# Asking for the experts' results inside their block, and holding VectorE's first split behind the first gather

## The chip, the cores and the metric

The kernel runs on one core of one Trainium2 chip, as one program in one launch. The metric is the device time of an execution in microseconds (us). Before the change it was 2298.77 us, the median of three runs (2298.0 to 2299.25). The execution that the profiler recorded took 2295.68 us, of which 2294.0 us lie between its first and its last instruction; all durations below come from that one execution.

## The reference, cut to what matters

The reference is one layer of a perceiver on 32 x 64 latent tokens of 256 features: cross-attention to a context, a selective state-space block, and a mixture of experts, each added to the tokens. The change lies in the last of the three:

```python
def _L0_ffn_ref(x, router_w, router_b, w1, b1, w2, b2):      # x: 2048 normalized tokens x 256
    probs = softmax(x @ router_w.T + router_b)                # 8 experts
    topk_w, topk_idx = top_k(probs, 2); topk_w /= topk_w.sum(-1)
    h = gelu(einsum('td,efd->tef', x, w1) + b1)               # 1024 hidden features
    y = einsum('tef,edf->ted', h, w2) + b2
    return sum over the two chosen experts of topk_w * y
```

## The kernel before

The kernel is a chain of blocks (`nc.Block()`). A block holds one instruction list for each engine, and at its end every engine drains and meets the others; GpSimd (POOL) collects the arrivals and then releases all. What an engine does in the next block starts after that.

**Routing.** `route` sorts the 4096 pairs of token and chosen expert (2048 tokens, two experts each) into slots by expert. 256 slots make a block of work (`SLOTS`), which belongs to one expert; there are 23 of them (`BLOCKS`), with two tiles of 128 rows each (`ST`). The normalized tokens lie in the DRAM buffer `d.rows`. For each slot, `row_in` says which row of it is to be read and `row_out` to which row of the DRAM buffer `d.results` its output goes, so that the two results of each token lie at known rows.

**Experts.** `experts` runs the 23 blocks of work, with all buffers doubled (`par` is the parity):
- SP loads the two weight matrices of the block's expert (`load_weights`, L1777 on, two transfers of 1 MB) into `w1` and `w2`. These are four slices of `s.xs`, a buffer of 32 KB on each partition that the state-space block has left. It waits until the weights of two blocks before have been split. The first load is issued in `route`.
- POOL issues indirect transfers, two for each block of work: the gathers of rows (`gather`, L1849 to 1853) ahead of the block's matmuls and the stores of results (`store`, L1855 to 1858) behind them. It makes their descriptors itself.
- ScalarE (ACT) rounds the weights to `w1_hi` and `w2_hi`. VectorE (DVE) subtracts them from the weights to get `w1_lo` and `w2_lo` (`split_w1` and `split_w2`, the groups `w_lo` of L1882 and L1890 in the profile). Rows and hidden values are split in the same way, and TensorE (PE) makes three products for each matrix product.
- PE turns the gathered rows around first (`turn`, group `turned`, L1972), ACT and DVE split them (`x_hi` L1936, `x_lo` L1895), and PE multiplies by `w1` (`up`, L1987) and `w2` (`down`, L2001). DVE adds the second bias (`y_out`, L1922).

At the block's start DVE chooses the row numbers of the first two blocks of work (`choose_rows_in`, L1899), waits for the biases and splits the first `w1` as soon as ACT has rounded it (L1925 to 1930). POOL waits for both choices, and then issues the four gathers (L1869 to 1871). At the end POOL waits for the last `y_out`, issues the two last stores, and waits until the stores of both parities have landed (L1873 to 1876). Then the block ends on all engines.

**Combining.** `combine` is a block of its own. SP asks for all results in four groups of 1 MB (L2021), into four buffers `fetched` that stand in the memory that the experts' buffers have left. DVE waits for a group and adds its two results for each token, times their weights, to `x_tok`: eight instructions for a group, 32 in all (L2041). SP stores each finished group in four transfers (L2027) and waits for the last to land.

Functions that the change touches, with the lines of the profile:

Of the kernel before, what the change touches and what calls it, by code (L numbers as in the profile page):

```python
# [12 lines left out]
F32 = mybir.dt.float32  # L13
# [5 lines left out]
P = 128  # L19
BATCH, LATENTS, DIM = 32, 64, 256  # L20
KEYS = 1601
TOK = BATCH * LATENTS
# [68 lines left out]
GT = TT // LN_GROUPS  # L91
# [1694 lines left out]
def experts(nc, d, s):  # L1786

    with ExitStack() as ctx:
# [3 lines left out]
        def sem(name):  # L1792
            return ctx.enter_context(nc.semaphore(name))
# [17 lines left out]
        down = [ctx.enter_context(nc.psum_tensor(f"down{i}", [P, BANK], F32)) for i in range(ST)]  # L1811
        rows_in = [sb(f"rows_in{i}", [P, ST], U32) for i in range(2)]
        rows_out = [sb(f"rows_out{i}", [P, ST], U32) for i in range(2)]
        rows_in_chosen = sem("rows_in_chosen")
        biases_loaded, w_loaded = s.biases_loaded, s.w_loaded
        rows_loaded = [sem(f"rows_loaded{i}") for i in range(2)]
        y_stored = [sem(f"y_stored{i}") for i in range(2)]
# [13 lines left out]
        @block.sync  # L1831
        def _(sp):
            def load(j, par, more):
                if isinstance(j, int) and j == 0:
                    return

                at_least(sp, w1_split, j - 1)
                at_least(sp, w2_split, j - 1)
                load_weights(sp, d, s, j, par)

            each_block(sp, load)

        def is_block(j):

# [2 lines left out]
        @block.gpsimd  # L1847
        def _(pool):
            def gather(j, par):  # L1849
                for t in range(ST):  # L1850
                    nc.gpsimd.indirect_dma_start(rows[par][:, t, :], None, d.rows,
                                                 bass.IndirectOffsetOnAxis(rows_in[par][:, t:t + 1], 0)) \
                        .then_inc(rows_loaded[par], 16)

            def store(j, par):  # L1855
                for t in range(ST):
                    nc.gpsimd.indirect_dma_start(d.results, bass.IndirectOffsetOnAxis(rows_out[par][:, t:t + 1], 0),
                                                 y[par][:, t, :], None).then_inc(y_stored[par], 16)

            def beside(j, par, more):  # L1860
                if is_block(j + 2):
                    pool.wait_ge(rows_in_chosen, j + 3)
                    pool.wait_ge(rows_turned, j + 1)
                    gather(j + 2, par)
                if not isinstance(j, int) or j > 0:
                    pool.wait_ge(y_done, j * ST)
                    store(j - 1, 1 - par)

            pool.wait_ge(rows_in_chosen, 2)  # L1869
            gather(0, 0)  # L1870
            gather(1, 1)
            each_block(pool, beside)
            pool.wait_ge(y_done, BLOCKS * ST)  # L1873
            store(BLOCKS - 1, (BLOCKS - 1) % 2)
            for par in range(2):
                pool.wait_ge(y_stored[par], 16 * ST * ((BLOCKS + 1 - par) // 2))

        @block.vector
        def _(dve):
            def split_w1(j, par):  # L1880
                dve.wait_ge(w1_hi_done, j + 1)
                nc.vector.tensor_tensor(w1_lo[par][:, :, :], w1[par], w1_hi[par][:, :, :].bitcast(F32),  # L1882
                                        ALU.subtract).then_inc(w1_split, 1)
                e = dve.value_load(s.block_expert[0:1, bass.ds(j, 1)], min_val=0, max_val=EXPERTS - 1)
                nc.vector.tensor_copy(b1[par][:, :], b1_all[:, bass.ds(e, 1), :].rearrange("p a k -> p (a k)")) \
                    .then_inc(b1_chosen, 1)

            def split_w2(j, par):
                dve.wait_ge(w2_hi_done, j + 1)
                nc.vector.tensor_tensor(w2_lo[par][:, :, :], w2[par], w2_hi[par][:, :, :].bitcast(F32),  # L1890
                                        ALU.subtract).then_inc(w2_split, 1)

            def split_rows(j, par):
                dve.wait_ge(x_hi_done, j + 1)
                nc.vector.tensor_tensor(x_lo[par][:, :, :], turned[:, :].rearrange("p (k n) -> p k n", k=KD),  # L1895
                                        x_hi[par][:, :, :].bitcast(F32), ALU.subtract).then_inc(x_split, 1)

            def choose_rows_in(j, par):
                nc.vector.tensor_copy(rows_in[par][:, :], s.row_in[:, bass.ds(j * ST, ST)]).then_inc(rows_in_chosen, 1)  # L1899

            def compute(j, par, more):
                if is_block(j + 2):
                    choose_rows_in(j + 2, par)
                split_w2(j, par)
                for q in range(QUARTERS):
                    dve.wait_ge(gelu_done, (j * QUARTERS + q + 1) * FQ)
                    part = slice(q * FQ, (q + 1) * FQ)
                    nc.vector.tensor_copy(h_hi[:, part, :], hidden[:, part, :]).then_inc(h_hi_done, 1)
                    dve.wait_ge(h_hi_done, j * QUARTERS + q + 1)
                    nc.vector.tensor_tensor(h_lo[:, part, :], hidden[:, part, :], h_hi[:, part, :].bitcast(F32),  # L1910
                                            ALU.subtract).then_inc(h_split, 1)
                    if more and q == 0:
                        split_w1(j + 1, 1 - par)
                if more:
                    split_rows(j + 1, 1 - par)
                e = dve.value_load(s.block_expert[0:1, bass.ds(j, 1)], min_val=0, max_val=EXPERTS - 1)
                at_least(dve, y_stored[par], (j - par) // 2 * 16 * ST if isinstance(j, int) else (j - par) * (8 * ST))

                nc.vector.tensor_copy(rows_out[par][:, :], s.row_out[:, bass.ds(j * ST, ST)])
                for t in range(ST):  # L1920
                    dve.wait_ge(down_done, j * ST + t + 1)
                    nc.vector.tensor_tensor(y[par][:, t:t + 1, :], down[t][:, 0:DIM].rearrange("p (a n) -> p a n", a=1),  # L1922
                                            b2_all[:, bass.ds(e, 1), :], ALU.add).then_inc(y_done, 1)

            choose_rows_in(0, 0)  # L1925
            choose_rows_in(1, 1)
            dve.wait_ge(biases_loaded, 32)
            split_w1(0, 0)
            split_rows(0, 0)
            each_block(dve, compute)  # L1930
# [79 lines left out]
def combine(nc, d, s):  # L2010

    with ExitStack() as ctx:  # L2012
        fetched = [ctx.enter_context(nc.sbuf_tensor(f"fetched{g}", [P, GT, 2, DIM], F32)) for g in range(LN_GROUPS)]
        added = ctx.enter_context(nc.semaphore("c_added"))
        block = ctx.enter_context(nc.Block())
        results = d.results[0:2 * TOK, :].rearrange("(t p) n -> p t n", p=P)

        @block.sync
        def _(sp):
            for g in range(LN_GROUPS):  # L2020
                sp.dma_start(fetched[g][:, :, :, :].rearrange("p t i n -> p (t i) n"),  # L2021
                             results[:, 2 * g * GT:2 * (g + 1) * GT, :]) \
                    .then_inc(s.group_loaded[g], 16)
            for g in range(LN_GROUPS):
                sp.wait_ge(added, 2 * GT * (g + 1))
                for i in range(TILE_STEPS):
                    sp.dma_start(d.out.rearrange("(b t i) n -> i b t n", b=BATCH, i=TILE_STEPS)[i]  # L2027
                                 [:, g * GT:(g + 1) * GT, :],
                                 s.x_tok[BATCH * i:BATCH * (i + 1), g * GT:(g + 1) * GT, :]).then_inc(s.stored, 16)
            sp.wait_ge(s.stored, 16 * TILE_STEPS * LN_GROUPS)  # L2030

        @block.vector
        def _(dve):
            for g in range(LN_GROUPS):
                dve.wait_ge(s.group_loaded[g], RESULTS_LOADED)
                for i in range(2):
                    if i > 0:
                        dve.wait_ge(added, 2 * GT * g + GT)
                    for t in range(GT):
                        x = s.x_tok[:, g * GT + t, :]  # L2040
                        nc.vector.scalar_tensor_tensor(x, fetched[g][:, t, i, :],  # L2041
                                                       s.weight[:, i, g * GT + t:g * GT + t + 1], x,
                                                       ALU.mult, ALU.add).then_inc(added, 1)


def perceiver(nc, d):
    with ExitStack() as ctx:
# [29 lines left out]
        with ExitStack() as inner:  # L2077
# [31 lines left out]
            s.biases_loaded = inner.enter_context(nc.semaphore("biases_loaded"))  # L2109
            s.w_loaded = [inner.enter_context(nc.semaphore(f"w_loaded{i}")) for i in range(2)]  # L2110
            route(nc, d, s, xn, logits_bank)
            experts(nc, d, s)
        combine(nc, d, s)


# [51 lines left out]
```

## Time and profile before

| | us |
|---|---|
| median of three runs | 2298.77 |
| the profiled execution | 2295.68 |
| its span, first to last instruction | 2294.0 |
| the experts' block: first instruction (weights rounded by ACT) | at 1967.38 |
| last `y_out` of the experts on DVE begins | at 2258.49 |
| first fetch of results issued by SP | at 2271.19 |
| first addition of results on DVE begins | at 2276.76 |

Times are us from the span's start. Engines: PE is TensorE's matmuls, DVE VectorE, ACT ScalarE, POOL GpSimd, SP the engine that issues most transfers. A name with a q (POOLq, SPq) is that engine's sequencer: its waits, branches, drains and semaphore instructions, and, for SP, the issue of transfers. A row of the timeline gives start, duration, engine, line, operation, output <- inputs, and in brackets how long the engine sat idle before and what ended it. Rows of one line of the kernel give the count, the shortest, median and longest duration in ns, and the first and last start. The transfer of data runs beside the engines, and "to landing" is the time from the issue of a transfer to its last semaphore count.

### The profile page before, as it was taken

How to read it: one execution, taken by the hardware profiler on the slowest of the kernel's cores; microseconds unless marked ns; L12 is line 12 of the kernel's file. 1: busy time of each engine (PE TensorE's matmuls, PEld its weight loads, DVE VectorE, ACT ScalarE, POOL GpSimd, SP SyncE). 2: the span in 40 equal slices, each digit the busy share in tenths (PEclk: the TensorE clock that was granted, in tenths of full speed). 3: DMA queues.
4: the chain of work that ended last, by engine and by line, in shares of the span. 5: the costliest groups of instructions: out<-in, count | busy, mean ns of one | idle time of the engine just before them, and what ended most of it. 6: DMA issues, size and time to landing. Idle time of an engine off the chain costs nothing. (4 is left out here: it accounts for less than half of the span.)

```text
span 2294.0 us, 65086 instructions
## 1 busy us (share of the span) xinstructions
PE 2110.6 (92%) x28676; PEld 1741.3 (76%) x28676; DVE 1426.7 (62%) x2619; ACT 1241.0 (54%) x1680; POOL 764.7 (33%) x571
## 2 busy tenths in 40 slices
PE   6999999999999999999999999789599997699993
PEld 4888889999999999999988988644132337599993
DVE  4655555555555555555555554446788875688885
ACT  2355555555555555555555554258799981365551
POOL 2223222222222222222222220000799962265551
PEclk8999999999999999999999999899899998799997
DMA  3111111111111111111111110214874531666663
GB/s 100 38 47 42 40 48 42 40 48 42 40 48 43 40 48 42 40 48 42 40 48 43 40 41 7 66 48 145 239 176 138 146 84 44 222 216 210 218 230 124
DMA packets 131138, 195.41 MB, mean 85 GB/s; under 512 B 18116, under 2 KB 109252, under 8 KB 130696
## 3 DMA queue, kind: packets, MB, share of 16 engines
q1 hardware_dynamic: 121832, 174.98, 25.4%
q0 software_dynamic: 4416, 12.06, 1.6%
q8 instruction: 226, 3.70, 0.7%
q10 hardware_dynamic: 4608, 4.20, 0.5%
q14 instruction: 56, 0.46, 0.1%
HBM read 159.61 MB, written 31.59 MB: 83 GB/s over the span
## 5 line engine op out<-in xcount | busy, mean ns | idle before, releaser
L543 DVE TENSOR_REDUCE max_part<-work 128x1 f32<-128x384 f32 (+1 forms) x1024 | 534.8, 569 | 179.7 <-PE work L671 156.3
L606 ACT ACTIVATE probs<-scores 128x1024 f32<-128x1024 f32 (+1 forms) x416 | 423.6, 1026 | 333.1 <-PE scores L696 321.8
L497 POOL TENSOR_TENSOR ctx_lo<-ctx_whole,ctx_hi 128x768 fp32r<-128x768 f32 (+1 forms) x128 | 231.2, 1807 | 1025.3 <-DVE ctx_hi L526 1013.6
L538 DVE SCALAR_TENSOR_TENSOR keys_lo<-work,bk,keys_hi 128x384 fp32r<-128x384 f32 (+1 forms) x256 | 162.5, 635 | 329.3 <-ACT keys_hi L585 329.3
L1307 POOL TENSOR_TENSOR decay<-steps_in,xn 128x1024 f32<-128x1024 f32 x126 | 243.7, 1970 | 132.3 <-POOLq L915 115.0
L690 PE MATMUL scores<-q_hi,keys_hi 64*128 64x256 f32 (+1 forms) x1664 | 253.2, 283 | 2.0 <-issue 1.3
L690 PE MATMUL scores<-q_hi,keys_lo 64*128 64x256 f32 (+1 forms) x1664 | 249.2, 278 | 1.1 <-issue 1.0
L690 PE MATMUL scores<-q_lo,keys_hi 64*128 64x256 f32 (+1 forms) x1664 | 249.0, 277 | 0.7 <-issue 0.7
L661 PE MATMUL work<-wv_hi,ctx_hi 128*128 128x256 f32 (+1 forms) x832 | 244.3, 294 | 0.2
L661 PE MATMUL work<-wv_hi,ctx_lo 128*128 128x256 f32 (+1 forms) x832 | 234.6, 282 | 0.0
L661 PE MATMUL work<-wv_lo,ctx_hi 128*128 128x256 f32 (+1 forms) x832 | 234.4, 282 | 0.0
L585 ACT ACTIVATE keys_hi<-work,bk 128x384 fp32r<-128x384 f32 (+1 forms) x256 | 152.5, 596 | 143.6 <-PE work L651 143.6
L671 PE MATMUL work<-keys_hi,q_hi 64*128 64x384 f32 (+1 forms) x1024 | 217.3, 387 | 9.6 <-POOL q_lo L488 6.5
L710 PE MATMUL acc<-probs,values 128*17 128x64 f32 x13312 | 207.5, 219 | 7.4 <-issue 7.3
L710 PEld LDWEIGHTS acc<-probs,values 128*17 128x17 f32 x13312 | 188.9, 98 | 22.2 <-issue 9.7
L595 ACT COPY values<-work 128x512 f32<-128x512 f32 (+2 forms) x256 | 123.2, 481 | 125.6 <-PE work L661 116.0
L1428 PE MATMUL state<-steps_in,b_diag 64*128 64x512 f32 x512 | 147.4, 655 | 43.8 <-DVE state L1371 30.3
L661 PEld LDWEIGHTS work<-wv_hi,ctx_hi 128*128 128x128 f32 (+1 forms) x832 | 154.8, 186 | 30.5 <-DVE max_part L543 20.2
L690 PEld LDWEIGHTS scores<-q_hi,keys_lo 64*128 64x128 f32 (+1 forms) x1664 | 171.8, 181 | 4.5 <-issue 1.1
L696 PE MATMUL scores<-shifts,ones_row 64*128 64x512 f32 (+1 forms) x832 | 174.3, 391 | 0.6 <-issue 0.4
L690 PEld LDWEIGHTS scores<-q_hi,keys_hi 64*128 64x128 f32 (+1 forms) x1664 | 169.2, 181 | 7.2 <-ACT probs L606 2.0
L1371 DVE TENSOR_TENSOR state<-decay,state 128x1024 f32<-128x1024 f32 x126 | 154.6, 1227 | 31.5 <-ACT h L1325 16.7
(233 smaller groups left out, 4604.2 us busy)
## 6 DMA issues: line engine op xcount, KB each, us to landing
xs<-in_w_T SPq DMA_DIRECT2D x46, 1024.0 KB, 7.8
ctx_whole<-in_ctx_T SPq DMA_DIRECT2D x96, 384.0 KB, 3.3
steps_in<-scratch_results SPq DMA_DIRECT2D x256, 128.0 KB, 2.7
ctx_whole<-in_ctx_T SPq DMA_DIRECT2D x32, 449.0 KB, 3.4
scratch_results<-steps SPq DMA_DIRECT2D x16, 512.0 KB, 2.6
scratch_mixed<-mixed ACTq DMA_DIRECT2D x32, 128.0 KB, 3.2
scratch_z<-z SPq DMA_DIRECT2D x16, 256.0 KB, 3.7
zg<-scratch_z SPq DMA_DIRECT2D x16, 256.0 KB, 3.4
```

The costliest lines, as they stand in the source:

```text
L497: nc.gpsimd.tensor_tensor(ctx_lo[c][:, :, 0:n], s.ctx_whole[c % 2][:, :, 0:n], ctx_hi[c][:, :, 0:n].bitcast(F32), ALU.subtract).then_inc(l ...
L538: nc.vector.scalar_tensor_tensor(keys_lo[par][:, m, start:start + n], bank[:, 0:n], s.bk[:, m:m + 1], keys_hi[par][:, m, start:start + n]. ...
L543: nc.vector.reduce_max(max_part[par][:, place(pair), c:c + 1], bank[:, 0:CHUNKS[c][1]], AX) \
L585: nc.scalar.activation(keys_hi[par][:, m, start:start + n], bank[:, 0:n], ACT.Identity, bias=s.bk[:, m:m + 1]).then_inc(keys_hi_made, 1)
L606: nc.scalar.activation(probs[n % PROBS][0:rows, :], scores[slot][0:rows, :], ACT.Exp, scale=1.0 / HD ** 0.5).then_inc(exp_done, 1)
L661: last = nc.tensor.matmul(bank[0:rows, i * DIM:(i + 1) * DIM], x[c][:, k, at:at + rows], w[:, k, :], start=(n == 0), stop=(n == len(parts) ...
L671: last = nc.tensor.matmul(bank[:, 0:even(size)], q_hi[par][side(g), g // 2, at:at + P], keys_hi[par][side(g), g // 2, start:start + even(s ...
L690: last = nc.tensor.matmul(bank[0:rows, at:at + GCOLS], k[par][side(g), m, start:start + rows], q[par][side(g), m, :], start=(m == 0 and n ...
L696: last = nc.tensor.matmul(bank[0:rows, h * BANK:(h + 1) * BANK], ones[side(h), 0:rows], shifts[side(h), :], start=False, stop=True, skip_g ...
L710: last = nc.tensor.matmul(acc[32 * j:32 * j + VW, par * DIM + mixed_column(g):par * DIM + mixed_column(g) + LATENTS], s.values[par][0:rows ...
L1307: nc.gpsimd.tensor_tensor(decay[u % DS][:, :, 0:n], steps_in[t % LOADS][:, 0:1, 0:n].to_broadcast([P, 2, n]), a_rep[:, 2 * i:2 * i + 2, 0: ...
L1371: nc.vector.tensor_tensor(state[i][:, :, :], decay[u % DS][:, :, :], state[i][:, :, :], ALU.mult) \
```

## The change

Three things are changed. First, SP asks for the results in the experts' block, behind its last load of weights; it waits there until all weights are split and all stores of both parities have landed, which POOL waited for before. Second, the buffers `fetched` become the four slices of `s.xs`, which are `w1` and `w2` until then; so `combine` moves into the scope in which `s.xs` lives. Third, POOL issues the two gathers of the first block of work when the first choice of rows is made, then counts up a new semaphore `first_rows_asked`, and only then waits for the second choice; DVE waits for that semaphore ahead of its first `split_w1`.

```diff
@@ experts
-        rows_in_chosen = sem("rows_in_chosen")
+        rows_in_chosen, first_rows_asked = sem("rows_in_chosen"), sem("first_rows_asked")
...
             each_block(sp, load)
+            sp.wait_ge(w1_split, BLOCKS)
+            sp.wait_ge(w2_split, BLOCKS)
+            for par in range(2):
+                sp.wait_ge(y_stored[par], 16 * ST * ((BLOCKS + 1 - par) // 2))
+            results = d.results[0:2 * TOK, :].rearrange("(t p) n -> p t n", p=P)
+            for g in range(LN_GROUPS):
+                sp.dma_start(s.fetched[g].rearrange("p t i n -> p (t i) n"), results[:, 2 * g * GT:2 * (g + 1) * GT, :]) \
+                    .then_inc(s.group_loaded[g], 16)
...
+            pool.wait_ge(rows_in_chosen, 1)
+            gather(0, 0)
+            pool.sem_inc(first_rows_asked, 1)
             pool.wait_ge(rows_in_chosen, 2)
-            gather(0, 0)
             gather(1, 1)
             each_block(pool, beside)
             pool.wait_ge(y_done, BLOCKS * ST)
             store(BLOCKS - 1, (BLOCKS - 1) % 2)
-            for par in range(2):
-                pool.wait_ge(y_stored[par], 16 * ST * ((BLOCKS + 1 - par) // 2))
...
             dve.wait_ge(biases_loaded, 32)
+            dve.wait_ge(first_rows_asked, 1)
             split_w1(0, 0)
@@ combine
-        fetched = [ctx.enter_context(nc.sbuf_tensor(f"fetched{g}", [P, GT, 2, DIM], F32)) for g in range(LN_GROUPS)]
+        fetched = s.fetched
...
-            for g in range(LN_GROUPS):
-                sp.dma_start(fetched[g][:, :, :, :].rearrange("p t i n -> p (t i) n"),
-                             results[:, 2 * g * GT:2 * (g + 1) * GT, :]) \
-                    .then_inc(s.group_loaded[g], 16)
@@ perceiver
+            s.fetched = [s.xs[:, g, :].rearrange("p (t i n) -> p t i n", t=GT, i=2) for g in range(LN_GROUPS)]
             experts(nc, d, s)
-        combine(nc, d, s)
+            combine(nc, d, s)
```

## Rows read from the trace of the kernel before

**Rows 1.** The page: busy time, share of the span and instructions of each engine.
```profile
PE 2110.6 (92%) x28676; PEld 1741.3 (76%) x28676; DVE 1426.7 (62%) x2619; ACT 1241.0 (54%) x1680; POOL 764.7 (33%) x571
```
**Rows 2.** The chain that ended last, in order of time: start, duration, what.
```profile
2271.19 5.54 DMA fetched<-scratch_results
2276.76 1.68 DVE x_tok L2041 x4
...
2289.22 0.79 DVE x_tok L2041 x2
```
**Rows 3.** Windows of the end: length, busy time of each engine, PE clock, DMA share, GB/s.
```profile
2261.80:2263.20 1.40, 0.00 (x0) 0.00 (x0) 0.00 (x0) 0.00 (x0) 0.00 (x0) 1.00 0.27 94
2263.20:2271.15 7.95, 0.00 (x0) 0.00 (x0) 0.00 (x0) 0.00 (x0) 0.00 (x0) 0.50 0.00 0
2271.15:2276.75 5.60, 0.00 (x0) 0.00 (x0) 0.00 (x0) 0.00 (x0) 0.00 (x0) 0.50 0.73 235
2276.75:2290.05 13.30, 0.00 (x0) 0.00 (x0) 13.11 (x32) 0.00 (x0) 0.00 (x0) 0.50 1.00 335
2290.05:2294.00 3.95, 0.00 (x0) 0.00 (x0) 0.00 (x0) 0.00 (x0) 0.00 (x0) 0.50 0.52 133
```
**Rows 4.** Timeline of the end, POOL's last store and SP's fetches.
```profile
2260.79 0.97 POOL L1857 DMA_INDIRECT scratch_results<-y_out,rows_out  x1 [0.30 <-issue]
...
2271.19 5.64 SPq L2021 DMA_DIRECT2D fetched<-scratch_results  x4
```
**Rows 5.** Instructions of the experts' block end, L1788: count, durations in ns, starts.
```profile
L1788 SPq DRAIN  x1: 127/127/127, 2228.2 to 2228.2; - x1
...
L1788 POOLq COMPARE_BRANCH  x1: 33/33/33, 2263.2 to 2263.2; - x1
L1788 POOLq DRAIN  x1: 7578/7578/7578, 2263.4 to 2263.4; - x1
```
**Rows 6.** Time to landing of the stores (L1857), then of the fetches (L2021).
```profile
DMA to landing us min/median/max: 2.4/6.2/7.2
...
L2021 SPq DMA_DIRECT2D fetched<-scratch_results x4: 372/1080/2969, 2271.2 to 2273.9; - x4
...
DMA to landing us min/median/max: 5.5/9.2/11.3
```
**Rows 7.** Another POOL drain (L106), and POOL's timeline of that block.
```profile
L106 POOLq DRAIN  x3: 307/351/8221, 2.2 to 1899.8; - x3
...
1897.03 10.97 POOL L1502 TENSOR_TENSOR x_tok<-x_tok,win 128x256 f32<-128x256 f32 x16 [19.11 <-POOLq L1225]
```
**Rows 8.** POOL's wait behind its last stores (L1876), and the first of these two stores.
```profile
L1876 POOLq EVENT_SEMAPHORE  x1: 17/17/17, 2259.3 to 2259.3; - x1
...
2259.52 0.97 POOL L1857 DMA_INDIRECT scratch_results<-y_out,rows_out  x1 [6.92 <-DVE y_out L1922]
```
**Rows 9.** Timeline of the experts' start, DVE and POOL.
```profile
1967.40 0.24 DVE L1899 COPY rows_in<-row_in 128x2 uint32<-128x2 uint32 x2 [0.30 <-PEq L1547]
1969.38 2.29 DVE L1882 TENSOR_TENSOR w_lo<-xs,w_hi 128x2048 fp32r<-128x2048 f32 x1 [1.74 <-ACT w_hi L1941]
...
1968.12 1.14 POOL L1851 DMA_INDIRECT rows<-scratch_rows,rows_in  x1 [23.52 <-DVE rows_in L1899]
1969.57 2.93 POOL L1851 DMA_INDIRECT rows<-scratch_rows,rows_in  x1 [0.31 <-issue]
1972.81 0.95 POOL L1851 DMA_INDIRECT rows<-scratch_rows,rows_in  x1 [0.30 <-issue]
```
**Rows 10.** Timeline of the experts' start, PE.
```profile
1977.07 1.12 PE L1972 MATMUL turned<-ident,rows 128*128 128x128 f32 x4 [11.57 <-DMA rows<-scratch_rows,rows_in]
1979.68 0.55 PE L1987 MATMUL up<-x_hi,w_hi 128*128 128x256 f32 x1 [1.49 <-DVE x_lo L1895]
```
**Rows 11.** Windows of the experts' first block of work, columns as in rows 3.
```profile
1980.00:1984.00 4.00, 4.00 (x23) 4.00 (x23) 1.80 (x1) 1.33 (x2) 3.57 (x2) 0.58 0.20 38
1984.00:1990.00 6.00, 5.06 (x44) 4.86 (x42) 4.47 (x7) 6.00 (x11) 0.00 (x0) 1.00 0.99 352
```

More of the change, by code:

```diff
@@ L2012, in combine @@
     with ExitStack() as ctx:
-        fetched = [ctx.enter_context(nc.sbuf_tensor(f"fetched{g}", [P, GT, 2, DIM], F32)) for g in range(LN_GROUPS)]
+        fetched = s.fetched
         added = ctx.enter_context(nc.semaphore("c_added"))
         block = ctx.enter_context(nc.Block())
-        results = d.results[0:2 * TOK, :].rearrange("(t p) n -> p t n", p=P)
         @block.sync
         def _(sp):
-            for g in range(LN_GROUPS):
-                sp.dma_start(fetched[g][:, :, :, :].rearrange("p t i n -> p (t i) n"),
-                             results[:, 2 * g * GT:2 * (g + 1) * GT, :]) \
-                    .then_inc(s.group_loaded[g], 16)
             for g in range(LN_GROUPS):
```

## The prediction, made before the changed kernel was run

> **What bounds the kernel now.** I read the page first: PE is busy for 92% of the span [rows 1], and nothing in the diff touches its work. So the change can only shorten stretches in which PE stands still, and both of its halves lie at the edge of such a stretch.
>
> The chain of waits comes next. It ends in the fetch of the results, 5.54 us, and then DVE's additions [rows 2], and it can be followed back no further than the fetch's issue at 2271.19. The windows show why [rows 3]. From 2263.20 to 2271.15 no engine is busy and no DMA engine moves a byte: 7.95 us. The rows of the block's end name it [rows 5]: POOL passes its wait for the last stores at 2263.2, begins a drain at 2263.4, and this drain takes 7.578 us. It ends at 2270.95; the barrier follows, and SP's first fetch at 2271.19, so 0.24 us later. The fetch lands 5.54 us later, DVE adds for 13.30 us without a stall, and the last stores take 3.95 us [rows 2, 3].
>
> At the other edge, the timelines of the start [rows 9, 10]: POOL's second gather takes 2.93 us where the third takes 0.95. It begins 0.19 us after DVE's first w_lo and ends 0.83 us after it (1972.50 against 1971.67). PE's first turn waits for these rows, idle for 11.57 us until 1977.07.
>
> **The end of the experts' block.** The waits on the stores move from POOL to SP. The last store is issued at 2260.79 and lands 2.4 us later [rows 4, 6], at 2263.2. SP's other three waits are met earlier: the splits of weights end before the last products, and the last store is the last to land. So SP issues at about 2263.3 instead of 2271.19, and the first group lands 5.54 us later, at 2268.85. SP's queue holds nothing else: its last weights were loaded before its drain at 2228.2 [rows 5]. Its four issues take 5.64 us [rows 4], until 2268.95, and its own drain 0.127 us [rows 5]; so SP reaches the barrier at about 2269.1.
>
> What is late next is POOL's drain, since DVE can't enter the combining block before the barrier. POOL no longer waits ahead of it, so its sequencer reaches the drain at about 2259.3, where its last wait stands now [rows 8]. What those 7.578 us are, no row shows: POOL's last store was over at 2261.76 and all had landed at 2263.2. I bound it from both sides. If the time is counted from when the engine is done with its stores, the drain ends at 2261.76 + 7.58 = 2269.35. If it hangs on the landing of the last store or on something else behind that store, it ends where it ends now, at 2270.95. If it were counted from the sequencer's arrival it would end at 2266.9, and SP's 2269.1 would set the barrier. From the drain's end to SP's first instruction behind the barrier it was 0.24 us, and DVE's first instruction needs about as long: 0.30 us passed at the start of the experts' block [rows 9]. So DVE's first addition begins between 2269.4 and 2271.25, against 2276.76. The gain is 5.5 to 7.4 us; I take 6.3, between the two readings of the drain, as the rows favour neither.
>
> Behind that nothing grows. The four fetches last until 2263.3 + 14.0 = 2277.3 (the last is issued 2.7 us after the first and takes 11.3 us to land [rows 6]). DVE needs a new group every 3.3 us, so it reaches the fourth at 2279.3 at the earliest, 2.0 us after it landed. The 13.30 us of additions and 3.95 us of last stores [rows 3] move as they are. The fetch writes into the weights' memory instead of buffers of its own: same sizes, same lists of descriptors, no cost that I can name.
>
> A rule bears on the drain. The store's row ends at 2261.76, and the next POOL instruction starts 0.30 us after the one before wherever two gathers or stores follow each other [rows 4, 9]. The Trainium skill (Perfetto Trace Analysis, section DMA Instruction — SWDGE (GPSIMD)) says that such a row ends when the last processor of GpSimd has written its descriptors, and that the instruction's program completes only afterwards. By it the drain could be waiting for the rest of the last store, which ends at the same time whoever waits: a gain of 5.5 us, 2293.3 us. By the 0.30 us there is no such rest, and the drain's 7.58 us would be its own: a gain of 7.1 us or more, 2291.7 us.
>
> **The first gather.** The edit wants gather two done before DVE's w_lo begins. I don't think that it does this. A drain row and a wait row show that POOL's sequencer runs ahead of its engine. A drain of 8.221 us began at 1899.8, while the sixteen instructions that precede it in POOL's list ran until 1908.0 [rows 7]. And the wait that stands behind both last stores was passed at 2259.3, before the first of them began at 2259.52 [rows 8]. The new count is a sequencer instruction of the same kind, behind two gathers. It will be raised when they are handed over, at about 1967.6, and not when they are done. DVE does not want to begin before 1969.38, when ACT has rounded w1, so its new wait is met and costs nothing; what is queued behind it (the split, the bias copy, the rows' split) keeps its place. Waiting for one choice instead of two lets POOL start at most half of 0.24 us earlier [rows 9]; gather two then begins at 1969.45, still behind 1969.38, and is stretched as before. My value is zero. Bounds: below, if the count did come after gather two, w_lo would begin near 1970.5 and end at 1972.8, far ahead of 1979.68, where PE first uses it [rows 10]; so no loss. Above, 2.93 - 0.95 = 1.98 us, if it works in full.
>
> A second rule bears on that upper bound. Gather two was issued by 1972.50 and PE got its rows at 1977.07, 4.57 us later; the last store at the end, with no other traffic, landed 1.43 us after its row's end [rows 4, 6, 9, 10]. In between lie the loads of 2 MB of weights. The Trainium skill (DMA: Bandwidth & Descriptors, section SWDGE vs HWDGE vs iDMA) says that a DMA engine takes turns between its queues and switches at packet boundaries. By it gather two would not have to wait for the weights, and all of 1.98 us would be won if the edit works. The trace disagrees by 3.1 us, so some of it may be lost in the same queue.
>
> **The sum.** Profiled execution: 2295.68 us, which is 2294.0 of span and 1.68 around it. Less 6.3: 2289.4. The median of the runs lies 3.09 us above the profiled one, for which I correct: 2298.77 - 6.3 = 2292.5 us.
>
> **The rivals.**
> - *The gather works too.* If the count is raised behind gather two, rows come up to 1.98 us earlier, and the whole train of 23 blocks moves with PE. For it: only PE's first turn waits there, with 11.57 us of idle time [rows 10]. Against it: rows 7 and 8. PE also ran its first products at the lower of its two clock levels (mean grant 0.58 from 1980 to 1984, 1.00 after that [rows 11]); if the clock rises when it does now, half of the lead is lost. Worth 0 to 2.0, say 1.5: 2291.0 us.
> - *The drain lasts as long as there is traffic.* If POOL's drain looks at the DMA engines, the fetches that now run beside it hold it until they end: 2277.3 + 0.3 = 2277.6 for DVE, 0.8 us later than now, 2299.6 us. For it: the only long drain without visible work follows indirect transfers. Against it: the drain of 7.58 us began when all traffic had ended [rows 3, 5].
> - *The same mechanism, and slower.* If the 7.58 us are counted from the last packet of any queue, DVE begins at 2277.3 + 7.6 + 0.3 = 2285.2, 8.4 us later than now: 2307.2 us. It decides as soon as the drain can't start its count while SP's fetch runs. For it: before, the drain's row began 0.2 us after the last landing. Against it: that start was set by POOL's own wait, which met the landing.
>
> **How the numbers follow.** A measurement of this kernel can tell about 0.2%, 4.6 us, from no change. Forecast, 0.68: 2291.4 to 2293.3 by the bounds of the drain, and 2290.5 to 2294.3 with the scatter of the runs (0.8 below and 0.5 above their median). Gather works too, 0.14. Traffic holds the drain, no change, 0.12. Slower by the drain, 0.06. Of the first two, 0.04 falls to "same", since 5.5 is only 0.9 above 4.6. So faster 0.78, same 0.16, slower 0.06. The range goes from 2289.4 (gain 7.4 and the gather's 2.0) to 2294.6.
>
> **What would show it.** Right: SP's fetch within 0.2 us of the landing of the last store; POOL's drain row starting near 2259.3 on the old scale; DVE's first addition 8.6 to 10.5 us after the last store's issue (16.0 before); L1882's first row still 1.7 us after DVE's choices, gather two still near 2.9 us, PE's first turn 9.7 us after DVE's first choice. Wrong: a gather two of about 1 us (the first rival), or a drain that ends behind the last fetch (the others).

## The result, and the profile after

The changed kernel took 2290.07 us (median of seven runs, 2288.45 to 2296.54), the kernel before 2299.25 us beside it (seven runs, 2298.0 to 2301.17). The ratio is 0.9966 with a 95% interval of 0.9954 to 0.9978: 7.8 us faster, between 5.1 and 10.6. One execution of a kernel below (2391.01 us, of e9) lies far above the others of its kernel and is left out of that kernel's numbers. The profiled execution took 2290.02 us with a span of 2288.3 us, so 5.7 us less than the one of before.

The two profiled spans differ in three stretches. DVE's first choice of rows came at 1968.58 us, 1.18 later than before; nothing ahead of it was changed, and in the kernels below, where that code is the same too, it came between 1965.47 and 1972.41. From this choice to the start of the last `y_out` it took 291.70 us (291.43 before). From the issue of POOL's last store to the end of the span it took 26.07 us, against 33.17 before. So the end gained 7.10 us, and 1.18 + 0.27 of that were given back by stretches that the change did not speed up. I therefore count from these two marks below: "+c" is time after DVE's first choice of rows, "+s" is time after the issue of POOL's last store.

In the rows of the kernel after, line numbers have moved by up to 10, and the fetched results go by the name `xs`, as they lie in its slices.

The page's first part, of the kernel after (busy time, share of the span, instructions), which answers [rows 1]:

```profile
PE 2113.9 (92%) x28676; PEld 1743.3 (76%) x28676; DVE 1425.3 (62%) x2619; ACT 1241.1 (54%) x1680; POOL 764.9 (33%) x571
```

Instructions of the experts' block end of the kernel after, L1788, with durations in ns and starts; it answers [rows 5]:

```profile
L1788 POOLq EVENT_SEMAPHORE  x2: 17/17/17, 2270.8 to 2270.9; - x2
...
L1788 POOLq DRAIN  x1: 10065/10065/10065, 2260.7 to 2260.7; - x1
L1788 SPq DRAIN  x1: 123/123/123, 2270.4 to 2270.4; - x1
...
L1788 DVEq EVENT_SEMAPHORE  x1: 21/21/21, 2271.0 to 2271.0; - x1
```

Timeline of the end of the kernel after (start, duration, engine, line, operation; in brackets the idle time before and what ended it), which answers [rows 4]:

```profile
2260.96 0.97 POOL L1865 DMA_INDIRECT scratch_results<-y_out,rows_out  x1 [7.12 <-DVE y_out L1930]
2262.24 0.97 POOL L1865 DMA_INDIRECT scratch_results<-y_out,rows_out  x1 [0.30 <-issue]
...
2264.78 5.61 SPq L1848 DMA_DIRECT2D xs<-scratch_results  x4
...
2271.09 13.25 DVE L2045 SCALAR_TENSOR_TENSOR x_tok<-xs,weight,x_tok 128x256 f32<-128x256 f32 x32 [10.40 <-PEq L1788]
```

Read the two fences together. SP asks for the results at 2264.78, 2.54 us after the last store's issue (10.40 before). POOL's drain row now begins at 2260.7, ahead of both stores, and lasts 10.065 us, to 2270.8. The last store's row ends at 2263.21; from there to the drain's end it is 7.59 us, where the drain alone took 7.578 before. SP's own drain begins at 2270.4, so the two arrive almost together. DVE adds 0.29 us after POOL's drain, at +s 8.85 (15.96 before).

Windows of the end of the kernel after: length, busy time of PE, PE's weight loads, DVE, ACT and POOL with the number of instructions, PE clock, DMA share, GB/s; they answer [rows 3]:

```profile
2263.25:2271.05 7.80, 0.00 (x0) 0.00 (x0) 0.00 (x0) 0.00 (x0) 0.00 (x0) 0.61 0.68 221
2271.05:2284.38 13.33, 0.00 (x0) 0.00 (x0) 13.11 (x32) 0.00 (x0) 0.00 (x0) 0.50 1.00 313
2284.38:2288.30 3.92, 0.00 (x0) 0.00 (x0) 0.00 (x0) 0.00 (x0) 0.00 (x0) 0.50 0.51 134
```

The 7.95 us in which nothing moved and the 5.60 us of the first fetch [rows 3] have become one stretch of 7.80 us, in which the fetch runs beside the drain (221 GB/s over the whole stretch). The additions and the last stores are as long as they were.

Timeline of the experts' start of the kernel after, and the row of the new count (L1879); they answer [rows 9, 10]:

```profile
1968.58 0.24 DVE L1907 COPY rows_in<-row_in 128x2 uint32<-128x2 uint32 x2 [0.30 <-PEq L1547]
1970.58 2.29 DVE L1890 TENSOR_TENSOR w_lo<-xs,w_hi 128x2048 fp32r<-128x2048 f32 x1 [1.76 <-ACT w_hi L1950]
...
1969.30 1.14 POOL L1859 DMA_INDIRECT rows<-scratch_rows,rows_in  x1 [23.53 <-DVE rows_in L1907]
1970.75 2.95 POOL L1859 DMA_INDIRECT rows<-scratch_rows,rows_in  x1 [0.31 <-issue]
...
1978.19 1.11 PE L1981 MATMUL turned<-ident,rows 128*128 128x128 f32 x4 [11.51 <-DMA rows<-scratch_rows,rows_in]
```
```profile
L1879 POOLq EVENT_SEMAPHORE  x1: 17/17/17, 1969.5 to 1969.5; - x1
```

The count was raised at 1969.5, while gather one was still running (1969.30 to 1970.44) and 1.2 us before gather two began. What DVE's split waits for is ACT, as before; gather two takes 2.95 us, as before; PE turns the rows at +c 9.61 (9.67 before). This half of the change is in the code and does nothing.

### The profile page after: what moved, and what is told of

It reads as the page before. It is cut to its first block and busy times, and to the rows that moved or that the text cites. A ratio compares the mean times of both kernels' runs of the same rounds, so it can differ in the third digit from the quotient of the medians.

```text
span 2288.3 us, 65087 instructions
## 1 busy us (share of the span) xinstructions
PE 2113.9 (92%) x28676; PEld 1743.3 (76%) x28676; DVE 1425.3 (62%) x2619; ACT 1241.1 (54%) x1680; POOL 764.9 (33%) x571
```

## The experiments

Eleven kernels, in three groups that each shared their runs of the kernel before: 2299.04 us for e1, e2, e5 and e6; 2297.36 us for e3, e4, e7 and e8; 2297.28 us for e9, e10 and e11. A ratio is to the kernel before of the same group.

### e1 and e2: each half alone

e1 is the changed kernel without the count and its wait; e2 is the kernel before with only these two, the gather's half of the diff.

```diff
# e1, against the kernel after
-            pool.wait_ge(rows_in_chosen, 1)
-            gather(0, 0)
-            pool.sem_inc(first_rows_asked, 1)
             pool.wait_ge(rows_in_chosen, 2)
+            gather(0, 0)
             gather(1, 1)
...
-            dve.wait_ge(first_rows_asked, 1)
```

> The changed kernel without its gather half: POOL waits for both choices again, and VectorE's first split waits for nothing new. Theory (all of the gain is the end of the experts' block; the new count is raised ahead of the gather's work and holds nothing back): the same as the changed kernel, about 7 us under the kernel before, with the first addition 8.8 to 8.9 us after the issue of the last store, gather two near 2.9 us and PE's first turn 9.7 us after VectorE's first choice. Rival (the gather half gives a part of the measured 9 us): 1 us or more above the changed kernel.

> The kernel before with the gather half alone. Theory: no change, within 1 us of the kernel before; the first addition 16.0 us after the last store's issue, as before; gather two near 2.9 us. Rival (the gather half works): 1 to 2 us under the kernel before, gather two near 1 us, PE's first turn 1 to 2 us earlier after VectorE's first choice than 9.7 us.

e1 took 2291.4 us, ratio 0.9966 [0.9953, 0.9979], the same as the whole change, and its first addition is at +s 8.85. e2 took 2299.16 us, ratio 0.9997 [0.9988, 1.0006]; its gather two takes 2.96 us and PE turns at +c 9.45. The fetch is the gain. The gather's half is worth nothing that can be seen: its interval leaves room for 2.8 us at most, and its rows show no change.

### e5 and e6: the two things that the fetch's half does

The move takes a wait away from ahead of POOL's drain, and it puts the fetch beside the drain. e5 gives POOL its wait back and leaves the fetch with SP; e6 moves the wait to SP and leaves the fetch behind the barrier.

```diff
# e5, against the kernel after: behind POOL's last store
+            for par in range(2):
+                pool.wait_ge(y_stored[par], 16 * ST * ((BLOCKS + 1 - par) // 2))
# e6, against the kernel before: the same two lines from POOL's end to SP's
+            for par in range(2):
+                sp.wait_ge(y_stored[par], 16 * ST * ((BLOCKS + 1 - par) // 2))
...
-            for par in range(2):
-                pool.wait_ge(y_stored[par], 16 * ST * ((BLOCKS + 1 - par) // 2))
```

> The changed kernel, but POOL waits for the last stores to land as well, as before the change. Theory (POOL's drain costs 7.6 us of its own, counted from when POOL has nothing left to do): the drain begins at the landing again, 1.6 us later than POOL's last store ends, lasts 7.6 us, and the first addition comes 10.4 us after the last store's issue instead of 8.85: 1.6 us above the changed kernel. Rival (the drain is over at a fixed time behind the last store, whoever waits): 8.85 us again, and the drain's row shortened to about 6 us.

> The kernel before, but the waits on the last stores stand on SP and not on POOL; the fetch stays in the combining block. Theory (two separate gains: 1.6 us as the drain starts earlier, 5.5 us as the fetch runs beside it): the fetch is issued 8.8 us and the first addition begins 14.4 us after the last store's issue, against 16.0: 1.6 us under the kernel before. Rival (only the fetch's place matters): no change, 16.0 us.

e5: 2292.72 us, ratio 0.9974 [0.9963, 0.9986]. Its block end, L1788, columns as above:

```profile
L1788 POOLq DRAIN  x1: 7578/7578/7578, 2268.0 to 2268.0; - x1
L1788 SPq DRAIN  x1: 123/123/123, 2273.7 to 2273.7; - x1
...
L1788 DVEq EVENT_SEMAPHORE  x1: 21/21/21, 2275.8 to 2275.8; - x1
```

Behind its wait the drain takes 7.578 us again, to the nanosecond the value of before, although SP's fetches now run beside it. It ends at +s 10.17; SP has been at the barrier for 1.7 us by then. The first addition is at +s 10.46.

e6: 2296.02 us, ratio 0.9990 [0.9981, 1.0]. Its block end, L1788, and the timeline of SP and DVE:

```profile
L1788 POOLq DRAIN  x1: 10068/10068/10068, 2262.9 to 2262.9; - x1
```
```profile
2273.19 5.73 SPq L2021 DMA_DIRECT2D fetched<-scratch_results  x4
...
2278.79 13.26 DVE L2041 SCALAR_TENSOR_TENSOR x_tok<-fetched,weight,x_tok 128x256 f32<-128x256 f32 x32 [15.95 <-DMA fetched<-scratch_results]
```

The drain's row is the long one again, and it ends at +s 8.56 without any fetch beside it. The first addition is at +s 14.40. So the 7.11 us of the end split into 1.56 for the drain that no longer waits for the landing (e6: 15.96 to 14.40) and 5.50 for the fetch beside it (e5: 15.96 to 10.46). Their sum is 7.06.

### e7: a drain halfway

What are the 7.58 us? If POOL pays them for the indirect transfers that it has issued, an earlier drain takes some of them away from the end. e7 drains POOL once, behind the store of block 10, where 50 of the 92 transfers are issued.

```diff
# e7, against the kernel after: in POOL's list
                     store(j - 1, 1 - par)
+                if j == 11:
+                    pool.drain()
```

> The changed kernel with one more drain on POOL, in the twelfth block of work, when 50 of its 92 indirect transfers have been issued. If a drain behind indirect transfers has a fixed price, both drains take 7.6 us behind the end of the transfer before them. If the price goes by the transfers since the last drain, the one midway takes about 4.1 us and the last about 3.5. If it is paid once, the last one is short. The time should move by less than 1 us in the first case, and by up to 4 us to the better in the second.

One run: 2291.72 us. The two drains of e7 (L1877 is the new one, L1788 the block's end), and POOL's timeline around the new one:

```profile
L1788 POOLq DRAIN  x1: 5971/5971/5971, 2262.5 to 2262.5; - x1
L1788 SPq DRAIN  x1: 124/124/124, 2272.4 to 2272.4; - x1
```
```profile
L1877 POOLq DRAIN  x1: 14035/14035/14035, 2119.3 to 2119.3; - x1
```
```profile
2126.26 1.16 POOL L1865 DMA_INDIRECT scratch_results<-y_out,rows_out  x1 [0.31 <-issue]
2134.10 1.43 POOL L1859 DMA_INDIRECT rows<-scratch_rows,rows_in  x1 [6.69 <-issue]
```

The drain at the end is over at +s 4.46, 3.49 us after the row of the last store (0.97 us), where it was 7.59. 42 transfers lie behind the midway drain: 3.49 / 42 = 0.083 us for each, and 7.58 / 92 = 0.082. The price goes by what POOL has done since its last drain, and not by the last store, which is the same in both. These two points alone don't tell the transfers from the time since then, as the transfers come evenly over the block. An earlier drain of POOL does, one behind arithmetic and no indirect transfer (kernel after, POOL's last work and L408):

```profile
1385.09 1.04 POOL L488 TENSOR_TENSOR q_lo<-q_part_lo,head_mask 128x512 fp32r<-128x512 f32 x1
```
```profile
L408 POOLq DRAIN  x1: 2139/2139/2139, 1384.1 to 1384.1; - x1
```

POOL had not drained since 2.2 us, so for 1382 us, and yet this drain ended within 0.1 us of the end of POOL's work, as did the three others up to the experts' block. So time alone costs nothing, and the price belongs to the indirect transfers; what it counts of them stays open, as they are all alike. The midway drain itself does not fit: it ended at 2133.31, 5.89 us after the row of its last store, where 50 transfers would give 4.1. DVE was at work beside it, but no run separates that, so its 1.8 us stay open.

The time at the end hardly moved: the first addition is at +s 8.75, 0.10 us earlier. SP's row says why. Its four issues keep SP until 2272.4, which is +s 8.35, and the barrier waits for SP as well.

### e3, e4 and e9: the gather, and the weights ahead of it

e3 counts with an instruction of POOL's engine (a fill of the new buffer `asked`, one value on each partition), so that the count can't come before gather two is done. e4 leaves the count alone, and SP asks for the second block's weights only when the first rows have landed. e9 has e3's count, and SP waits for it too, ahead of the same weights.

```diff
# e3 and e9, against the kernel after: in POOL's list
-            pool.sem_inc(first_rows_asked, 1)
+            nc.gpsimd.memset(asked[:, :], 0.0).then_inc(first_rows_asked, 1)
# e4: in SP's load(), ahead of load_weights
+                if j == 1:
+                    sp.wait_ge(rows_loaded[0], 16 * ST)
# e9: in the same place, and e3's line
+                if j == 1:
+                    sp.wait_ge(first_rows_asked, 1)
```

> The changed kernel, but the new count is raised by a small instruction of POOL's engine (a fill of one element on each partition) that stands behind the two gathers, and not by its sequencer. So VectorE's split really waits. Theory (w_lo stretches gather two, and in the changed kernel the count came too early): gather two takes about 1 us instead of 2.95 and ends 3.1 us after VectorE's first choice instead of 5.1; w_lo begins near 3.4 us instead of 2.0. If the rows' packets take turns with the weights' on the DMA engines, PE's first turn comes 7.6 us after the choice instead of 9.6, and up to 2 us are gained. If they wait for the weights to land, it stays near 9.5 us and nothing is gained. Rival for the whole: gather two stays near 2.9 us, so that something other than VectorE stretches it.

> The changed kernel, but SP asks for the weights of the second block of work only when the first rows have landed. Theory (the first rows queue behind 2 MB of weights): gather two still ends 5.1 us after VectorE's first choice, and lands 1.4 us later; PE's first turn comes at 6.6 us instead of 9.6. Of these 3 us a part is given back in the second block of work, since its weights land near 15.5 us and ACT would round them from 14.3 us on: 1.5 to 3 us under the changed kernel. Rival (the rows land late for another reason): PE's first turn stays near 9.6 us, and the kernel is no faster or slower by the late weights.

> The changed kernel with the count raised by POOL's engine behind the two gathers, and SP waiting for the same count before it asks for the second block's weights. So the rows' descriptors are there before the weights' are. Theory (gather two was held back first by VectorE and then by 2 MB of weights in the same DMA engines): gather two takes 1 us, the rows land about 1.5 us after it, and PE's first turn comes 4.6 to 5.1 us after VectorE's first choice, against 9.6 in the changed kernel, 8.0 with the count alone, 7.0 with the weights held until the rows land. The weights land near 12.2 us, before ScalarE wants them at 12.7, so that nothing is given back there; a part is lost if PE's clock rises no earlier. 3 to 4.6 us under the changed kernel at the last output. Rival (one of the two covers the other): PE's first turn at 7 us or later.

Timeline of the start of e3 (POOL, DVE, PE), then of e4 (SP, PE, ACT), then of e9 (POOL, DVE, SP, PE, ACT):

```profile
1971.01 0.96 POOL L1860 DMA_INDIRECT rows<-scratch_rows,rows_in  x1 [0.31 <-issue]
1971.95 0.13 POOL L1880 MEMSET asked<- 128x1 f32 x1
1972.27 3.01 POOL L1860 DMA_INDIRECT rows<-scratch_rows,rows_in  x1 [0.19 <-issue]
...
1972.17 2.29 DVE L1891 TENSOR_TENSOR w_lo<-xs,w_hi 128x2048 fp32r<-128x2048 f32 x1 [3.09 <-POOL asked L1880]
...
1976.85 1.11 PE L1982 MATMUL turned<-ident,rows 128*128 128x128 f32 x4 [9.90 <-DMA rows<-scratch_rows,rows_in]
```
```profile
1978.61 0.38 SPq L1780 DMA_DIRECT2D xs<-in_w_T  x1
...
1977.89 1.11 PE L1983 MATMUL turned<-ident,rows 128*128 128x128 f32 x4 [8.92 <-DMA rows<-scratch_rows,rows_in]
...
1986.62 1.90 ACT L1952 CAST w_hi<-xs 128x2048 fp32r<-128x2048 f32 x1 [1.00 <-DMA xs<-in_w_T]
```
```profile
1967.63 0.95 POOL L1862 DMA_INDIRECT rows<-scratch_rows,rows_in  x1 [0.31 <-issue]
1968.58 0.12 POOL L1882 MEMSET asked<- 128x1 f32 x1
...
1968.79 2.29 DVE L1893 TENSOR_TENSOR w_lo<-xs,w_hi 128x2048 fp32r<-128x2048 f32 x1 [3.08 <-POOL asked L1882]
...
1969.47 0.38 SPq L1780 DMA_DIRECT2D xs<-in_w_T  x1
...
1970.43 1.12 PE L1984 MATMUL turned<-ident,rows 128*128 128x128 f32 x4 [6.86 <-DMA rows<-scratch_rows,rows_in]
...
1978.35 1.91 ACT L1953 CAST w_hi<-xs 128x2048 fp32r<-128x2048 f32 x1 [0.18 <-DMA xs<-in_w_T]
```

In e3 DVE's split is released by the new instruction, gather two takes 0.96 us instead of 2.95, and the stretched gather is the third one, for which nobody waits yet. PE turns at +c 8.00 (9.61 in the kernel after), and the first `y_out` begins at +c 25.34 (26.82). In time this is not resolved: 2291.15 us, ratio 0.9968 [0.9956, 0.9981]. Nor is it at the last `y_out`, +c 289.96: kernels that leave the start alone have it between 290.41 and 291.80.

In e4 PE turns at +c 7.02, 2.6 us earlier. Gather two is as slow as ever, but its rows are with PE 1.90 us after it is done, where it was 4.49 in the kernel after (1973.70 to 1978.19). The weights come late instead: ACT waits 1.00 us for them. The first `y_out` begins at +c 25.34 as well, the last at 290.51, inside the scatter; 2290.45 us, ratio 0.9963 [0.9949, 0.9978]. Of the 1.5 to 3 us that were expected, neither the time nor the last `y_out` shows anything.

e9 has both gains and nearly nothing of the loss, as SP asks 4.00 us after the choice instead of 7.74. PE turns at +c 4.96, ACT waits 0.18 us, the first `y_out` is at +c 22.47 and the last at 286.79, well outside the scatter. 2284.75 us (median of five, 2282.02 to 2288.48), ratio 0.9949 [0.9936, 0.9962].

### e8, e10 and e11: without the barrier

The next wait at the end is the barrier itself. e8 puts the additions and the last stores into the experts' block, so that DVE waits for the fetch alone and POOL's drain runs beside the additions. e10 also fetches in eight halves of 0.5 MB, each with a count of its own. e11 is e10 with e9's two edits.

```diff
# e8, against the kernel after: at the end of SP's and DVE's lists in experts(), and combine() is gone
+            for g in range(LN_GROUPS):
+                sp.wait_ge(added, 2 * GT * (g + 1))
...
+            for g in range(LN_GROUPS):
+                dve.wait_ge(s.group_loaded[g], RESULTS_LOADED)
...
-def combine(nc, d, s):
# e10, against e8: SP's fetches, and DVE's order in the same manner
+                for half in range(2):
+                    tiles = slice(half * GT // 2, (half + 1) * GT // 2)
+                    sp.dma_start(s.fetched[g][:, tiles, :, :].rearrange("p t i n -> p (t i) n"),
+                                 results[:, 2 * g * GT + half * GT:2 * g * GT + (half + 1) * GT, :]) \
+                        .then_inc(half_loaded[half][g][0], 16)
```

> The changed kernel with the additions and the last stores in the experts' block too, so that the combining block is gone and no barrier stands between fetch and additions. Theory (after the change the drain sets the start of the additions, and the fetch is late next): the first addition comes 8.1 us after the last store's issue, when the first fetch has landed, instead of 8.85; 0.7 us under the changed kernel, too little for the times to tell. POOL's drain still ends 8.6 us behind the last store, now beside the additions. Rival (the drain was hidden already, and something else sets the additions' start): 8.85 us again.

> The changed kernel with additions and last stores in the experts' block, as in the run with one block, and the results fetched in eight transfers of 0.5 MB instead of four of 1 MB. Theory (with the drain beside it, the first fetch's size sets the start of the additions): the first addition comes 6.5 to 7.0 us after the last store's issue instead of 8.4 (one block) or 8.85 (the changed kernel), the last one at 19.7 to 20.3 instead of 21.1 or 21.6: 1.3 to 1.9 us under the changed kernel. Rival (the additions catch up with the data): the additions start early but wait for later fetches, and the last one comes at 21 us or later.

> Both of the runs before it in one kernel: the rows' gather first, and the end in one block with eight fetches. Theory (the two lie at the two ends of a train of 23 blocks of work that is bound by PE): the gains add up, 4.5 to 6.5 us under the changed kernel, 12 to 14 under the kernel before. Rival (they share something): the sum is short by more than 1.5 us.

Timeline of the end of e8, then of e10 (DVE and SP):

```profile
2271.43 13.26 DVE L1955 SCALAR_TENSOR_TENSOR x_tok<-xs,weight,x_tok 128x256 f32<-128x256 f32 x32 [9.91 <-DMA xs<-scratch_results]
...
2265.61 5.88 SPq L1849 DMA_DIRECT2D xs<-scratch_results  x4
```
```profile
2267.36 13.76 DVE L1962 SCALAR_TENSOR_TENSOR x_tok<-xs,weight,x_tok 128x256 f32<-128x256 f32 x32 [8.04 <-DMA xs<-scratch_results]
...
2263.42 7.63 SPq L1854 DMA_DIRECT2D xs<-scratch_results  x8
```

Now DVE is released by the transfer and not by a sequencer. e8's first addition is at +s 8.36, 0.49 us earlier; the first fetch took 5.80 us here (5.6 in the kernel after, 5.54 before [rows 2]), and these 0.2 us are missing from the gain: POOL's drain and the release together ended 0.75 us behind the landing in the kernel after. 2288.51 us, ratio 0.9955 [0.9942, 0.9968]. In e10 the first half lands 3.9 us after its issue, the additions begin at +s 6.49 and, at 13.76 instead of 13.25 us, end 1.86 us earlier than in the kernel after; the span ends at +s 24.20 (26.07). 2289.93 us, ratio 0.9967 [0.9954, 0.9979]: the trace shows 1.9 us that the timed runs don't resolve.

e11 took 2283.89 us, ratio 0.9946 [0.9933, 0.9958], the lowest median of all: by the ratio 12.4 us below the kernel before, though its time is not resolved from e9's. Its trace holds both gains whole: PE turns at +c 4.99, the last `y_out` begins at +c 287.12 (291.70 in the kernel after), and the span ends at +s 24.28. That is 4.6 + 1.8 = 6.4 us less than the kernel after; against the range of the unchanged starts (290.41 to 291.80) the first term is 3.3 to 4.7.

## Why the prediction was right, and where it was not

The mechanism at the end was the one forecast, and the time, 2290.07 us, lies in the range. The likeliest case's own range began at 2290.5, 0.4 us above it. By the time alone the rival with a working gather, 2291.0, lay nearer than the forecast of 2292.5; only e2 and gather two's 2.95 us rule it out.

- **SP asks at the landing.** Forecast 2.5 us after the last store's issue (2263.3 against 2260.79), measured 2.54.
- **POOL's drain is late next.** It is, with +s 8.56. Its size was left open between three readings, and 6.3 us was taken between the two of 5.5 and 7.1. The drain goes by the end of POOL's own work: 7.59 us behind the row of the last store, so 7.1 us. This is the term that was mis-sized, by 0.8 us. The Trainium skill (Perfetto Trace Analysis, section DMA Instruction — SWDGE (GPSIMD)) says that such an instruction's program completes only after the end of its row. The reading of 5.5 us could take the drain for such a rest of the last store. The runs decide against that: behind the same last store the drain ended at +s 8.56 here, at 10.17 in e5 and at 4.46 in e7.
- **SP at the barrier at about 2269.1, 8.3 us after the last store's issue.** Its drain begins at +s 8.21. It is so close behind POOL's 8.56 that a shorter drain, in e7, gained 0.10 us.
- **Behind that nothing grows.** The additions take 13.25 us, the last stores 3.92. The last fetch landed 14.5 us after the first was issued (12.1 us for the last, issued at 2267.2), 0.5 us later than forecast, and still ahead of DVE.
- **The gather's half is zero.** Right in its result, and for the reason given: the count is a sequencer's instruction. Its moment was given too early: 0.2 us after the choice (1967.6 against 1967.40), measured 0.9 us (1969.5 against 1968.58). It was still 1.1 us ahead of DVE's split (1970.58), so nothing hung on it here. The expected start of POOL earlier by half of 0.24 us did not come either: gather one begins 0.72 us after the first choice in both kernels.
- **The rival "the gather works too"** does not hold for this change, but its size was sound at PE: e3 makes it work, and PE turns 1.6 us earlier (1.5 was said), which the time does not resolve. Some of the 1.98 us was to be lost behind the weights. In e3 the rows are with PE 4.88 us after their gather is done, in e4 and e9, where no weights are asked for ahead of them, 1.90 and 1.85. The Trainium skill (DMA: Bandwidth & Descriptors, section SWDGE vs HWDGE vs iDMA) has each DMA engine take turns between its queues at packet boundaries. By it, as the prediction put it, gather two would not have to wait for the weights; these runs disagree by 3 us. The rows don't wait for all of the weights either, which turns would explain: in e3 they are down at 1976.8, 5.8 us after gather two's issue, and the second weight matrix, asked for earlier, at 1978.2.
- **The two rivals by traffic**, no change and slower, fall with e5: 7.578 us of drain with and without fetches beside it.
- **The sum.** The profiled execution was to lose 6.3 us and lost 5.66: 7.10 at the end, less 1.18 ahead of the experts' block and 0.27 in the train. The correction of 3.09 us from the profiled execution to the median held before and not after, where the two are 0.05 us apart. Between the medians lie 9.2 us, by the ratio 7.8. The same code ahead of the block differs by up to 6.9 us between the profiled executions (1965.47 to 1972.41), and no run tells why. So there is luck in the time: the range allowed the runs 0.8 us below and 0.5 above their median, and the seven runs of the kernel after spread from 1.6 below to 6.5 above.

## What to carry to other kernels

A load at the start of a block can be asked for in the block before, beside the drains of its end, if its buffers are free by then; what is gained is bounded by the next arrival at the barrier, so read that one before the gain is written down (here +s 8.56 of POOL and 8.33 of SP, 0.2 us apart). A count that is to mean "done" has to be raised by an instruction of the engine, or by the transfer's landing, and not by its sequencer: the one cost 0.13 us and moved PE by 1.6, the other did nothing. Where an engine waits for rows, look at what was asked for just ahead of them: holding 2 MB of weights back by 3.3 us was worth 3.0 us at PE's first turn (e3 to e9), the gather itself 1.6.

## What the runs showed of the hardware that was not expected

- A drain of POOL behind indirect transfers has a price of its own. It begins when POOL's work is done, or, where a wait stands ahead of the drain (before, e5), when that is met: 7.58 us behind 92 transfers, 3.49 behind 42 (e7, one execution), less than 0.1 us behind none. Before the change no byte moved and no engine worked during it. Only the midway drain of e7, 5.89 us behind 50, doesn't lie on that line.
- This price runs beside traffic at no loss: 7.578 us alone and 7.578 us with the fetches beside it (e5).
- A gather of 0.95 us took 2.9 to 3.0 us in every kernel here when DVE's 2.29 us split of the weights had begun up to 0.2 us ahead of it. When the second is spared, it is the third, so the cost moves to the gather that DVE meets.
- PE's first matmuls ran at the lower of its two clock levels (0.50, which is 1.2 GHz). The windows of the kernel after, then of e9, from the first `up` on, columns as above:

```profile
1980.80:1985.10 4.30, 4.30 (x20) 4.30 (x21) 2.12 (x1) 1.30 (x2) 3.68 (x2) 0.50 0.19 37
1985.20:1988.40 3.20, 3.20 (x29) 3.20 (x29) 1.78 (x3) 3.20 (x6) 0.00 (x0) 1.00 0.92 357
```
```profile
1973.05:1977.90 4.85, 4.85 (x23) 4.85 (x24) 2.11 (x2) 1.86 (x3) 3.58 (x3) 0.50 1.07 370
1978.05:1980.90 2.85, 2.85 (x27) 2.85 (x26) 1.74 (x3) 2.67 (x5) 0.00 (x0) 1.00 1.03 404
```

  PE had stood idle for 11.51 us ahead of its first turn in the one and for 6.86 us in the other. The clock was granted in full 4.4 and 4.9 us after the first `up`, so nearly all of e9's lead of 4.65 us was kept (4.35 at the first `y_out`). The rise does not simply move with the work, as it came 3.2 us after the first `up` in e4, 3.6 before the change and 5.4 in e3; yet e3 too kept 1.48 of its 1.61 us. The fear that a lead is lost to the clock, by half, did not come true here.
